# Degrees and first propagation in one loop, graph attention by heads, gated units with features on partitions

**Trace summary.** One profiled execution on the slowest core, in us unless ns is written; L12 is line 12 of the kernel. 1 busy time (PEld: TensorE's weight loads), 2 busy tenths in 40 slices (PEclk: granted clock), 3 DMA queues, 4 the chain that ended last, 5 costly groups with the idle time before them and its releaser, 6 DMA issues. The chain is left out here.

```text
span 3771.7 us, 59049 instructions
## 1 busy us (share of the span) xinstructions
PE 2851.0 (76%) x22324; PEld 2020.7 (54%) x22324; DVE 2569.9 (68%) x5634; ACT 1532.6 (41%) x1673; POOL 100.4 (3%) x192
## 2 busy tenths in 40 slices
PE   0395598898489688999999636788887767777873
PEld 0243397788444333444445524667676546666763
DVE  7405676667422456676666767889998488988986
ACT  7201377678200000000000116666665376767771
POOL 0000000000000000000000000100000010100100
PEclk9997798899699799999999868899998889988987
DMA  9580132222166392222221002211221111221110
GB/s 411 210 306 35 39 97 74 77 83 84 47 209 217 124 370 92 72 73 72 71 73 45 0 18 73 73 70 60 74 74 37 39 71 55 74 74 55 56 55 19
DMA packets 79506, 363.89 MB, mean 96 GB/s; under 512 B 13176, under 2 KB 19104, under 8 KB 65696
## 3 DMA queue, kind: packets, MB, share of 16 engines
q1 hardware_dynamic: 78016, 358.96, 27.5%
q10 hardware_dynamic: 1248, 1.98, 0.1%
HBM read 359.19 MB, written 1.70 MB: 96 GB/s over the span
## 5 line engine op out<-in xcount | busy, mean ns | idle before, releaser
L1621 ACT ACTIVATE ta_junk<-ta_p,ta_neg_thr 128x3327 bf16<-128x3327 f32 x182 | 558.9, 3071 | 98.9 <-DVE ta_neg_thr L1722 84.7
L1256 PE MATMUL psum<-sa_wa,h 128*128 128x512 f32 (+1 forms) x1092 | 523.9, 567 | 0.0
L721 PE MATMUL psum<-l_v,l_g 128*128 x8112 | 442.6, 195 | 40.9 <-DVE l_g L653 40.7
L1193 DVE SCALAR_TENSOR_TENSOR sa_wa<-sa_adj,psum 128x512 f32<-128x512 f32 (+1 forms) x546 | 344.0, 646 | 165.6 <-PE psum L1236 153.8
L684 ACT ACTIVATE l_sign<-l_lb,l_r 128x896 bf16<-128x896 f32 (+1 forms) x416 | 376.1, 977 | 82.6 <-DVE l_g L653 82.1
L721 PEld LDWEIGHTS psum<-l_v,l_g 128*128 128x128 bf16 x8112 | 371.0, 98 | 69.7 <-issue 43.6
L1517 PE MATMUL psum<-l_keys,ta_q 64*128 64x416 f32 x832 | 232.6, 684 | 137.1 <-DVE ta_p L1685 137.0
L1600 ACT COPY ta_pT<-psum 128x512 f32<-128x512 f32 (+1 forms) x364 | 189.8, 556 | 274.7 <-PE psum L1528 271.9
L1256 PEld LDWEIGHTS psum<-sa_wa,h 128*128 128x128 f32 x1092 | 204.2, 192 | 174.4 <-issue 148.3
L1528 PE MATMUL psum<-ident,ta_p 128*128 128x128 f32 x1352 | 209.2, 290 | 107.6 <-ACT ta_pT L1600 65.5
L1216 ACT COPY l_esT<-psum 128x512 f32<-128x512 f32 (+1 forms) x7 | 3.9, 556 | 624.9 <-PE psum L1226 624.9
(11 more groups left out here) (355 smaller groups left out, 4555.7 us busy)
## 6 DMA issues: line engine op xcount, KB each, us to landing
hT<-in_adj_tiles SPq DMA_DIRECT2D x52, 1664.0 KB, 6.8
degree_rows<-in_adj SPq DMA_DIRECT2D x26, 1664.0 KB, 12.0
pr_adj_l<-in_adjT SPq DMA_DIRECT2D x26, 1664.0 KB, 6.8
ss_adj<-in_adjT SPq DMA_DIRECT2D x52, 832.0 KB, 4.4
cw_adj<-in_adjT SPq DMA_DIRECT2D x52, 832.0 KB, 7.0
sa_adj<-in_adjT SPq DMA_DIRECT2D x156, 256.0 KB, 2.7
l_adj<-in_adjT SPq DMA_DIRECT2D x52, 448.0 KB, 3.3
l_adj<-in_adjT SPq DMA_DIRECT2D x52, 384.0 KB, 3.1
```

The source lines that it names most:

```text
L721: last = nc.tensor.matmul(k.ps[:, i, cols], g[:, u, m, at] if m < H else mask[:, u, at], v[:, ds(j, 1), s, cols].rearrange("p o c -> p (o ...
L1193: nc.vector.scalar_tensor_tensor(wa[:, n % 2, h, 0:w], a[:, n % ring, 0:w], 0.0, k.ps[:, Q + h, 0:w], MIN if s else MAX, MUL).then_inc(m.w ...
L1256: nc.tensor.matmul(k.ps[:, ACC + h, 0:w], k.h[:, j, :], wa[:, n % 2, h, 0:w], start=s == 0 and j == 0, stop=False, skip_group_check=True). ...
L1621: nc.scalar.activation(junk[:, :], row_of(i), func, bias=neg_thr[:, i % 2:i % 2 + 1], accum_out=column).then_inc(counted, 1)
```

**Old kernel.**

| what | value |
|---|---|
| time, median of 3 | 3772.97 us (3770.88 to 3779.0) |
| the profiled execution | 3773.43 us, span 3771.7 us |
| busy in the span | PE 2851.0 us (76%), DVE 2569.9 us (68%), ACT 1532.6 us (41%) |
| degree pass | first reduction starts at 11.63 us, last at 112.93 us |
| norm, scaling | 117.75 us to 148.3 us |
| norm of layer 1 starts | 319.60 us |
| tables and spread rows of layer 1 | 345.9 us to 437 us |
| column groups of layer 1 | 437 us to 982 us |
| gated units | 2063.4 us to 2201.7 us |

**Task.**

```python
def _L0_gnn_ref(x, adj, W, b):
    D = jnp.sum(adj, axis=1)
    d_inv_sqrt = jnp.power(D + 1e-09, -0.5)
    adj_norm = adj * d_inv_sqrt[:, None] * d_inv_sqrt[None, :]
    return jax.nn.relu((adj_norm @ x) @ W.T + b)

def _L1_gnn_ref(H, A, W, a_l, a_r):              # 4 heads of 32
    mask = A + jnp.eye(n) > 0
    Wh = (H @ W.T).reshape(n, HEADS, D_K)
    e = score_l[:, :, None] + score_r.T[None, :, :]
    e = jnp.where(e >= 0, e, 0.2 * e)
    alpha = jax.nn.softmax(jnp.where(mask[:, None, :], e, -jnp.inf), axis=2)
    return jax.nn.elu(jnp.einsum('nhm,mhd->nhd', alpha, Wh).reshape(n, OUT_DIM))

def _gru_cell(x, hstate, Wih, Whh, bih, bhh):    # twice in layer 2
    gi = x @ Wih.T + bih
    gh = hstate @ Whh.T + bhh
    r = jax.nn.sigmoid(ir + hr)
    z = jax.nn.sigmoid(iz + hz)
    n = jnp.tanh(inn + r * hn)
    return (1.0 - z) * n + z * hstate
# layer 2 returns de[:, None] * edge_output + dn[:, None] * node_output

h = jnp.maximum(_layernorm(x, axis=-1), 0.0)
x = x + _L0_gnn_ref(h, adj, ...)                 # and so on for layers 1, 2, 3
```

**Change tried.**

`load_constants`, `propagate` and the first norm become one stage, `load_and_propagate`, which loads rows and columns in turn. Its root and scaling are taken per tile of nodes. In layer 1, the tables of the two kinds are cast on ScalarE while the rest is subtracted on VectorE, with the spreading matmuls in the same stage; in the main loop gates are made and waited for head by head, the positive mask's product is added into the columns of the heads, and the ends of a column group are spread over the first steps of the next. `gru_pair` computes both units by banks of 512 nodes with features on partitions and turns their sum back. `HEADROOM` of layer 2's windows goes from 75.0 to 30.0.

```diff
-            load_constants(k, c)
-            layer_norm(k, "l0")
             layer0(k, c)
...
-        propagate(k, y, "l0")
+        load_and_propagate(k, c, z, dinv)
...
+def load_and_propagate(k, c, y, dinv):
+    ring, row_ring = 3, 3
...
+            for j in range(T + 1):           # SyncE
+                if j < T:
+                    load_rows(j)             # waits for summed and negatives of j - 3
+                if j:
+                    load_columns(j - 1)      # waits for used of j - 4
...
+            def find_negatives(j):           # ScalarE
+                act.wait_ge(rows_loaded[j % row_ring], (j // row_ring + 1) * 16)
+                if j:
+                    act.wait_ge(negatives, j)
+                nc.scalar.activation(below_junk[:, :], rows[:, j % row_ring, :], ACT.Relu, scale=-1.0,
+                                     accum_out=below[:, j:j + 1]).then_inc(negatives, 1)
+            def take_root(j):
+                act.wait_ge(summed, j + 1)
+                nc.scalar.activation(root[:, j:j + 1], shifted[:, j:j + 1], ACT.Sqrt).then_inc(rooted, 1)
+            for j in range(T):
+                take_root(j)
+                find_negatives(j)
...
+            for j in range(T):               # VectorE, after the norm
+                if j + 1 < T:
+                    add_up(j + 1)
+                one = slice(j, j + 1)
+                dve.wait_ge(rooted, j + 1)
+                inverse_root(dinv[:, one], shifted[:, one], root[:, one], ratio[:, one])
+                nc.vector.tensor_scalar(y[:, j, :], k.h[:, j, :], dinv[:, one], None, MUL).then_inc(scaled, 1)
...
+            for j in range(T):               # TensorE
+                pe.wait_ge(scaled, j + 1)
+                pe.wait_ge(loaded[j % ring], (j // ring + 1) * 16)
+                for b, col, w in BANKS:
+                    last = nc.tensor.matmul(k.psf[:, col:col + w], y[:, j, :], a[:, j % ring, col:col + w],
+                                            start=j == 0, stop=j == T - 1)
+                last.then_inc(used, 1)
...
 def layer1(k, c):
...
-                split_bf16(link, nc, [v[:, :, n, :] for n in range(3)], vf[:, :, :])
...
+                for s in range(3):           # ScalarE
+                    cast_part(s, 0)
+                    cast_part(s, 1)
+                    spread(s + 1)
...
+                for s in range(3):           # VectorE
+                    spread(s + 1)
+                    if s < 2:
+                        reduce(s, 0)
+                        reduce(s, 1)
+                    negate(s)
...
-                        nc.vector.tensor_tensor(g[:, u, :, 0:w], sign[:, u, :, 0:w],
-                                                unmasked[:, u, 0:w].unsqueeze(1).to_broadcast([P, H, w]), ALU.is_gt
-                                                ).then_inc(g_ready, 1)
...
+                for h in range(H):
+                    dve.wait_ge(signs_ready, j * H + (ic * T * H + h + 1))
+                    nc.vector.tensor_tensor(g[:, u, h, 0:w], sign[:, u, h, 0:w], unmasked[:, u, 0:w], ALU.is_gt
+                                            ).then_inc(g_ready, 1)
...
+                for j in range(2 * ring):
+                    compare(ic, j, j % ring, j // ring)
+                    if ic and j == 0:
+                        take_sums(ic - 1)
+                    elif ic and j == 1:
+                        average(ic - 1)
+                    elif ic and j == 3:
+                        add_elu(ic - 1)
...
-                        for i in range(n):
-                            for m in range(H + 1):
-                                cols = slice(m * GC, (m + 1) * GC) if m < H else slice(H * GC, VC)
...
+                        for m in range(H + 1):
+                            cols = slice(m * GC, (m + 1) * GC) if m < H else slice(OC, VC)
+                            if m < H:
+                                pe.wait_ge(g_ready, j * H + (ic * T * H + m + 1))
+                            for i in range(n):
+                                at = slice(i * P, (i + 1) * P)
+                                into = k.ps[:, i, cols] if m < H else (
+                                    k.ps[:, i, 0:OC].rearrange("p (h d) -> p h d", h=H)[:, :, MC:GC])
                                 for s in range(3):
...
-        gru(k, nsT, c["ewihT"], c["ewhhT"], c["ebih"], c["ebhh"], "edge")
-        gru(k, esT, c["nwihT"], c["nwhhT"], c["nbih"], c["nbhh"], "node")
+        gru_pair(k, c, nsT, esT)
...
+            def multiply(b, kind):           # TensorE
+                if b:
+                    pe.wait_ge(gated[kind], 2 * b)
+                    pe.wait_ge(mixed[kind], b)
+                    if kind:
+                        pe.wait_ge(added, b)
+                for part in (RESET, UPDATE):
+                    gate = slice(part * P, (part + 1) * P)
+                    nc.tensor.matmul(bank(kind, part, w), wih[:, gate], inT[:, at], start=True, stop=False)
+                    nc.tensor.matmul(bank(kind, part, w), whh[:, gate], k.hT[:, at], start=False, stop=True
+                                     ).then_inc(made[kind], 1)
...
+            for b in range(NB):
+                multiply(b, 0)
+                if b:
+                    turn(b - 1)              # 4 transposes of the sum of both units into bank 4
+                multiply(b, 1)
+            turn(NB - 1)
...
+            for b in range(NB):              # VectorE
+                candidate(b, 0)
+                blend(b, 0)
+                if b:
+                    add_to_rows(b - 1)
+                candidate(b, 1)
+                blend(b, 1)
+            add_to_rows(NB - 1)
```

More of the change, by code:

```diff
@@ L203, in _ @@
                 last.then_inc(turned, 1)
[L206 to L268, removed]
@@ L271, in load_constants @@
[L271 to L353, removed]
@@ L356, in late_weights @@
 def late_weights(k, c, until_layer3):
     nc, d = k.nc, k.d
-    rows = dict(ebih=3 * P, ebhh=3 * P, nbih=3 * P, nbhh=3 * P, ln_g=P, ln_b=P)
+    rows = dict(ln_g=P, ln_b=P)
     kept = dict(l3w1T=(P, D_ATTN), l3w2T=(P, P), l3w3T=(P, D_ATTN), u1T=(P, STEPS * P), u2T=(P, STEPS * P), ln_g=(P, P),
@@ L438, in _ @@
                     dve.wait_ge(made, b + 1)
-                    for t in range(col // P, (col + w) // P):
-                        ins = nc.vector.scalar_tensor_tensor(z[:, t, :], k.psf[:, t * P:(t + 1) * P],
-                                                             dinv[:, t:t + 1], c["b0"][:, :], MUL, ADD)
-                        if t == T - 1:
-                            link(ins)
-                link(nc.vector.scalar_tensor_tensor(k.x[:, :, :], z[:, :, :], 0.0, k.x[:, :, :], MAX, ADD))
+                    first, end = col // P, (col + w) // P
+                    for t in range(first, end):
+                        link.count(nc.vector.scalar_tensor_tensor(z[:, t, :], k.psf[:, t * P:(t + 1) * P],
+                                                                  dinv[:, t:t + 1], c["b0"][:, :], MUL, ADD))
+                    link.settle()
+                    nc.vector.scalar_tensor_tensor(k.x[:, first:end, :], z[:, first:end, :], 0.0, k.x[:, first:end, :],
+                                                   MAX, ADD)
 def diagonal_block(engine, j, i0, n, spare):
@@ L509, in _ @@
                                             u8[:, :], start=True, stop=True)
-                last.then_inc(wh_made, 1)
+                last.then_inc(scored, 1)
+                pe.wait_ge(ub_ready, 1)
+                for h in range(H):
+                    for b, col, w in BANKS:
+                        if h and b in (0, 2):
+                            pe.wait_ge(lb_dve, (h - 1) * len(of_dve) + b // 2 + 1)
+                        elif h:
+                            pe.wait_ge(lb_act, (h - 1) * len(of_act) + [x[0] for x in of_act].index(b) + 1)
+                        elif b % 2 == 0:
+                            pe.wait_ge(wh_dve, b // 2 + 1)
+                        else:
+                            pe.wait_ge(wh_act, b // 2 + 1)
+                        nc.tensor.matmul(k.psf[:, col:col + w], ub[:, h, :], k.hT[:, col:col + w], start=True,
+                                         stop=True).then_inc(lb_made, 1)
@@ L512, in _, with spread, cast_part @@
             @block.scalar
             def _(act):
+                def spread(h):
+                    for b, col, w in of_act:
+                        act.wait_ge(lb_made, h * NB + b + 1)
+                        nc.scalar.copy(lb[:, h, col:col + w], k.psf[:, col:col + w]).then_inc(lb_act, 1)
+                def cast_part(s, which):
+                    if s == 0:
+                        act.wait_ge(weighted, which + 1)
+                    else:
+                        act.wait_ge(reduced, (s - 1) * 2 + which + 1)
+                    nc.scalar.copy((delta if which else beta)(s), vf[:, which, :, :, :]).then_inc(cast, 1)
@@ L527, in _ @@
+                act.wait_ge(tabled, 4)
             @block.gpsimd
```

(207 more changed lines are left out.)

276 lines of the change are left out of this document (144 added, 132 removed).

**Predicted.** The prediction took the kernel as a chain of stages with different limits, three stretches changed and the rest untouched. Its terms, 78 + 38 + 40 + 22 = 178 us, gave 3595 us, range 3550 to 3650.

**Outcome.** The edit saved 6.7% of the run time.

The kernel takes 3520.56 us (median of 4, 3520.0 to 3524.42) against 3773.6 us before (median of 4): the ratio is 0.9332, 95% interval 0.9319 to 0.9346, 253 us less. The profiled execution after has a span of 3518.2 us, 253.4 us under the span before.

The account below looks back on a forecast made before the run.

Parts of the forecast that it names:

- Merging degree pass and propagation: Before layer 1: one load-bound loop moves 52 slabs at 4 us, 208 us, layer 0 ending near 241 us, minus 78 us.
- The table split on two engines: Layer 1's tables: casts go to ScalarE, the spreading matmuls run underneath, about minus 38 us.
- The boundaries between column groups: Layer 1's column groups: TensorE's 17 us per boundary falls to about 5 us; three boundaries and last tail, minus 40 us.
- The step that failed: Layer 1's column-group loop: it keeps its matmuls and its pace is expected to stay, no gain forecast.
- a threat that head groups might multiply: Layer 1's steps: five head groups each paying 0.95 us add 3.8 us to 104 steps, 395 us, ending 3990; slower 0.03.
- The gated units: VectorE loses bias add and half the final adds, TensorE waits inside banks; about 16 us per 512 columns, minus 22 us.

**Why the prediction was right in direction and too small.**

The main cause of the measured 253 us, as far as one edit can be named, is the order of two loops on TensorE in layer 1's column groups. Exchanged alone in the kernel before, with nothing else changed, they brought it from 3773 to 3672 us. In the kernel after, the old order together with one wait per step for the gates of all heads took 3614.51 us, 94 us more than 3520.56 us; the one wait without the old order took 3537.69 us, so the order is 77 us of the 94. The trace shows how: each step over a row tile needs 15 addresses that depend on the loop's register. With tiles outside, they belong to the first 15 matmuls, which then start 0.124 us apart, while later ones start about 0.03 us apart. With heads outside, only the first three of each 21 matmuls need a new address, and the register operations for it run beside matmuls that are already queued. The step over seven tiles falls from about 4.75 to 3.82 us. With the slow order kept and the addresses made constants by writing the loop out, the kernel took 3527.08 us. The next largest part of the 253 us is the merging of the degree pass with the first propagation, 72.5 us.

The Trainium skill, page "Advanced Engine Details and Errata", section "Sequencer Loop", says that a control instruction is executed in the sequencer's microcode, and that other engine instructions can be read and queued meanwhile. The traces agree as far as they go: after the change weight loads start 0.03 us apart (425.876, 425.905, 425.936, 425.966 us) between two register operations at 425.871 and 425.995 us. Where fifteen of these come in a row, nothing runs beside them and TensorE gets one matmul in 0.124 us. The page's section "Engine Queue Depths" gives 64 for TensorE; no run here measures the depth.

Point by point:

- Merging degree pass and propagation was forecast at 4 us a slab, bound by the load, with some 30 us for the norm, the loop ending at 228 us and layer 0 at 241 us: minus 78 us. In the steady part a pair of slabs took 7.97 us (two steps of products start at 205.34 and 213.31 us), as forecast. The loop's products ended at 232.7 us and layer 0 at 247.1 us, minus 72.5 us, with the DMA engines 93% busy over the loop. The mechanism was right and the end 6 us too hopeful; 208 us of load and 30 us of norm make 238 us and not 228 us, so some overlap was assumed without being named.
- The table split on two engines with the spreading beneath it was forecast at minus 38 us. It gave 34.4 us: right, 4 us too hopeful.
- The boundaries between column groups were forecast at 17 us falling to 5 us, with the tail minus 40 us. They fell to between 3.2 and 4.3 us, and start, boundaries and tail gave 45.3 us. The size was right, but the prediction gave the moved work no price where it went. In the fifth step of each later group TensorE stands 2.3 to 2.8 us for gates, which come late after VectorE's work on the previous group. The matmuls of all groups take 392.1 us after, and 376.2 us in the kernel before with only the loops exchanged.
- The step that failed: "The loop itself keeps its matmuls and I expect its pace to stay". It kept its matmuls, and its pace went from 474.9 us to 392.1 us for the four groups. These 83 us alone are more than the whole error of 74 us. I had the row in hand, a first dozen of matmuls at 1.48 us where later ones take 0.53 us, and used it as a threat that head groups might multiply. I did not ask what that 0.95 us was. The register operations beside it say that 15 of them come in a row there. Their number stays 15 a step in the new order, and only their place changes. So no head group paid the 0.95 us: the 84 matmuls of all four heads take 2.70 us.
- The gated units were forecast at about 16 us per 512 nodes of both units and minus 22 us. The mechanism was there: TensorE stands about 5 us in each of five banks and 3.4 us in a sixth until the previous bank's adds are done, 28.4 us in all. The term was mis-sized: the bank took 18.6 us in the mean of four, no less than the 2 x 9.2 us before. The 11.6 us that the stage gave come from its ends, most of them likely from the second unit's own start, 7.5 us before, which is gone; the trace does not divide them further. What the 16 us left out is the clock. After the first stand, of 4.98 us, the granted clock is 0.50 for 5.3 us, the 1.2 GHz level, and a pair of products takes 2.04 us instead of 1.02 us. By estimate, half of the 5.3 us, some 2.6 us, is the price of the slow matmuls, on top of the stand; behind the second stand the slow stretch is 3.5 us. No run tried to take that wait away.
- Waiting for the gates head by head was given no term. It is worth 17 us (3537.69 us with one wait for all four heads).

**What to carry to other kernels.**

Where a loop's first instructions are slow and the engine shows busy, look at the sequencer's register operations: count how many addresses depend on the loop's register and how many instructions stand between them. Order the inner loops so that each new address is followed by many instructions that reuse it. Give work that is moved out of a gap a price where it goes. And price an idle gap on TensorE with the slow matmuls that follow it.

**What was not expected of the hardware.**

- A pair of register operation and matmul is issued every 0.124 us, four times the 0.03 us of matmuls alone, though the operation itself is recorded at 46 ns.
- PE is shown as 100% busy in both orders (125.98 of 126.10 us and 101.45 of 101.50 us for 2730 matmuls). A matmul is recorded with some 190 ns, longer than the 124 ns between two starts, so gaps of that size are covered. The span per matmul, 46 ns against 37 ns, tells the orders apart, and so does the busy time of the weight loads, 116.71 us against 101.38 us.
- The kernel before with only the loops exchanged runs its groups in 376.2 us of matmul, 16 us less than the kernel after. The traces say where. The first group, which has no previous group to finish, takes 101.0 us there and 101.5 us in the kernel after; the other three are 3.2, 6.2 and 5.5 us longer in the kernel after. One part is the previous group's work inside the next: in the second group a stand of 2.34 us for gates, and behind it 3.4 us at a granted clock of 0.55. Another is the pace of the groups of six tiles, 3.46 us a step against 3.29 us; beside it the gates of a step take 1.97 us in four instructions against 1.76 us in one. No run tried either part alone.
